# Eight-bit exponents begin in the fifth batch, context rows asked for on ScalarE's queue, index tables behind the rows of x, only padding columns cleared

## The chip, the cores and the metric

The kernel runs on one core of a Trainium2 chip. The core has TensorE (PE, matrix products; its weight loads are listed as PEld), VectorE (DVE), ScalarE (ACT), GpSimd (POOL) and SyncE (SP, which here only issues DMAs). ACT and POOL can issue DMAs as well, and all queues feed the same 16 DMA engines. The metric is the time of one execution on the device in microseconds (us), the median of several runs; lower is better.

## The reference

The input is x, 8 sequences of 56 tokens of width 256, with a context of 8 x 1500 rows of width 256. Every stage is added to x after a layer norm:

```python
x = x + window_attention(ln(x), ctx, ids)     # 16 heads of 128, each token sees 9 context rows around its id
x = x + gelu_ffn(ln(x))                       # 256 -> 1024 -> 256, values rounded to steps of 0.1
x = x + masked_attention(ln(x), ctx, mask)    # one head over 1500 rows
x = x + mixture_of_experts_1(ln(x))
x = x + linear_attention(ln(x), ctx)          # relu features of keys, summed over 1500 rows, 16 heads
x = x + fp8_ffn(ln(x))                        # weights and values rounded to eight-bit floats
x = x + full_attention(ln(x), ctx)            # 16 heads of 128 over 1500 rows
x = x + mixture_of_experts_3(ln(x))
```

For the eight-bit layer each weight row is divided by its peak / 448, and each element is rounded to an eight-bit float: its exponent bits give the unit that it is rounded to.

## The kernel before, in words

The program is a list of stages, each a block in which every engine has its own instruction list, written out by hand; semaphores order them within a block, and a barrier of all engines ends it. So a stage ends when its last engine is done, POOL too, and the order of the instructions on each engine is that of the code.

**Stage 1, `window_attention` (lines 293 to 790).** SP issues in this order: the identity, the odd rows of x (`load_rows`, which waits until DVE has cleared `x_rows`), `w_kvc_t`, `w_kr2`, `w_dq`, `w_key`, `w_qr`, `rope_q` (L403 to L408), the six small index tables `seg_k`, `win_k`, `seq_row`, `seg_r`, `win_r`, `diag` (L411), `w_uv_t` and `w_o` (L413). ACT issues the even rows of x, `w_uq_t` and `w_uk_t` (L600). DVE does the layer norm, waits for all six tables, computes from them the rows to gather (`rows_at`, L692 to L694) and the mask (to L702), and then, for each of 8 pairs of heads, rotates the query products that PE left in PSUM (`rope_a` L711, `rope_b` L713, sums into `q_cat` L717). PE makes the products of a pair (L473, L475) in one of two sets of banks and for the third pair on waits for the rotation of the pair before the last; it waits for `w_qr` and `rope_q` before the first. ACT copies the rest of the products into `q_cat` (L616). POOL gathers context rows for each sequence (L426) into `got`, those of the first two as soon as `rows_at` is known. After the rotations PE turns the gathered rows of sequence 0 (L500); DVE clears `lat` (L723), the 8 x 512 columns that take the mixed values of all heads and padded tokens (56 tokens of each sequence in 64 columns), and copies its third of the turned rows to `got_t` (L730), ACT the other two thirds (L631); PE needs all three for the keys (`project`, L510, L513). Then the eight sequences follow in a software pipeline over PE, ACT, DVE and POOL.

**Stage 3, `memory_attention_and_features` (lines 902 to 1349).** A loop over the 8 sequences (batches 0 to 7). In each, PE makes keys (L1060), values (L1075), key features (L1093) and sums of features x values (L1116) for 12 tiles of 125 context rows, two tiles to a round; ACT applies relu (L1194); DVE splits keys (L1303), masks values (L1314) and adds up features, one instruction per tile (L1328, L1332), for which PE waits at the end of the batch (`key_sums`, L1127). Even batches hold the mixing of the masked attention, odd ones the scores of the next pair. Beside it, the weights of the eight-bit layer are prepared, 14 tiles (12 of 256 columns, 2 of 704): in batch 4 DVE finds the peak of each row (`peaks`), in batches 5, 6 and 7 it scales 5, 5 and 4 tiles and takes their exponent bits (`exponents`, `find_exponents`, L1548, L1549), one tile after every second feature tile; POOL rounds each tile in 6 instructions (`round`, L1558 to L1563) when its exponents are there. These roundings are the last work in POOL's list of the stage, and are first used in stage 6.

**Stage 7, `full_attention` (lines 1796 to 2336).** The 16 heads' queries are made first, in 4 turns of 4 heads (`turns` = 4, `WS` = 4). The weights of a head (256 KB) go to one of 4 slots (`weights`, L1871); a slot is asked for again when DVE has split its last contents (`w_lo_ready`, L2199). ACT's part of a turn is, per head, the upper half of the split of the weights two heads ahead (`split_weights`, L2094, which waits for that slot's DMA) and the copy of the head's product (`queries`, L2103). In turn 0, ACT and DVE also split the turned context of sequence 0 (`split_turned`, in two halves), which frees the buffer `raw`; the context rows of sequence 0 (1500 KB, 125 rows of 12 KB) then go to the same buffer. `context_rows(0)` asks for them in SP's list after the weights of turns 1 and 2 and before those of turn 3. They are needed after turn 3 (`split_rows`, L2088). The attention itself follows, with context for each sequence from SP.

## Time and profile before

| what | value |
|---|---|
| median of the runs | 1631.23 us (1630.98 to 1632.68) |
| profiled execution, its own time | 1632.84 us |
| its span | 1631.0 us |
| PE busy | 1495.8 us (92%) |
| PE weight loads busy | 1274.0 us (78%) |
| DVE busy | 1039.8 us (64%) |
| ACT busy | 721.5 us (44%) |
| POOL busy | 206.2 us (13%) |

Times in the views are counted from the span's start. A row of a timeline has the start, the duration (of all xN instructions of the row together, the first start to the last end), the engine (a "q" behind it means that the instruction only issues a DMA), the line and operation, output <- inputs, and in brackets how long the engine stood idle before it and what released it. The stages begin at about 0, 149 (the rounded feed-forward layer), 192 (memory attention), 548 (mixture of experts), 687, 725, 780 (full attention) and 1465 us.

### The profile page before, as it was taken

To read this page: it belongs to the slowest core of one execution; us is meant where nothing else is said; L and a number is where in the kernel's file an instruction comes from. 1 tells how busy PE (TensorE), PEld (TensorE's weight loads), DVE (VectorE), ACT (ScalarE), POOL (GpSimd) and SP (SyncE) were. 2 spreads that over 40 slices of the span, in tenths; PEclk is the share of its full clock that TensorE was granted. 3 is DMA by queue.
4 is the path that set the end of the run, shared out by engine and by line. 5 is a ranking of instruction groups with operands and counts; after the bars stand their busy time and mean duration, and the time that the engine had idled before them with its cause. 6 is when DMAs were issued, how large, how long until landed. Compare 5 with 4: busy or idle time off the path is not lost. (4 is left out here: it accounts for less than half of the span.)

```text
span 1631.0 us, 29120 instructions
## 1 busy us (share of the span) xinstructions
PE 1495.8 (92%) x11301; PEld 1274.0 (78%) x11306; DVE 1039.8 (64%) x1517; ACT 721.5 (44%) x1275; POOL 206.2 (13%) x210
## 2 busy tenths in 40 slices
PE   6897899999999499887789999999999999888998
PEld 3565677878788389765578999999999899787997
DVE  6684577779898566537665555555555555476665
ACT  2462254545454244332334444454444444454453
POOL 3420030000588400000000000000000000000000
PEclk9998899999999699989989999999999999998999
DMA  5213242121200233100320011011110120024331
GB/s 177 69 47 128 61 140 114 44 115 44 114 2 2 84 100 113 49 1 0 113 88 17 39 71 45 39 38 39 53 62 39 39 64 1 27 61 128 113 117 52
DMA packets 27784, 108.09 MB, mean 66 GB/s; under 512 B 5670, under 2 KB 7846, under 8 KB 23142
## 3 DMA queue, kind: packets, MB, share of 16 engines
q1 hardware_dynamic: 24198, 96.93, 17.6%
q0 software_dynamic: 2624, 7.77, 1.7%
q8 instruction: 83, 1.36, 0.4%
q10 hardware_dynamic: 848, 1.77, 0.3%
q14 instruction: 31, 0.25, 0.0%
HBM read 106.00 MB, written 0.46 MB: 65 GB/s over the span
## 5 line engine op out<-in xcount | busy, mean ns | idle before, releaser
L1995 PE MATMUL psum<-a_r_hi,a_p_store 125*128 125x256 f32 x1344 | 259.4, 279 | 1.5 <-issue 0.8
L2148 ACT CAST a_p_store<-psum 125x512 fp32r<-125x512 f32 x168 | 98.5, 586 | 288.4 <-PE psum L2011 286.3
L1995 PEld LDWEIGHTS psum<-a_r_hi,a_p_store 125*128 125x128 f32 x1344 | 216.0, 188 | 8.0 <-issue 1.0
L2282 DVE TENSOR_TENSOR a_p_store<-psum,a_p_store 125x512 fp32r<-125x512 f32 x168 | 116.2, 691 | 160.4 <-ACT a_p_store L2148 160.4
L1995 PE MATMUL psum<-a_r_lo,a_p_store 125*128 125x256 f32 x672 | 186.5, 278 | 0.0
L1194 ACT ACTIVATE c_feat<-psum 125x512 f32<-125x512 f32 x192 | 99.2, 603 | 96.7 <-PE psum L1093 94.5
L1995 PEld LDWEIGHTS psum<-a_r_lo,a_p_store 125*128 125x128 f32 x672 | 126.8, 189 | 6.3
L1972 PE MATMUL psum<-a_t_hi,a_q_hi 128*128 128x500 f32 x336 | 130.1, 443 | 0.1
L1332 DVE SCALAR_TENSOR_TENSOR c_w_all<-c_feat,c_mask_now,c_w_all 125x1024 f32<-125x1024 f32 x88 | 116.6, 1325 | 20.7 <-ACT c_feat L1194 17.6
L2260 DVE TENSOR_REDUCE a_neg_max<-psum 128x1 f32<-128x1500 f32 x56 | 96.4, 1721 | 26.3 <-DVE a_inv L2274 19.6
L2011 PE MATMUL psum<-ident,a_prob 128*125 128x128 f32 x672 | 101.7, 273 | 3.4 <-DVE a_p_store L2282 3.1
L1972 PE MATMUL psum<-a_t_lo,a_q_hi 128*128 128x500 f32 x336 | 103.9, 391 | 0.0
L1972 PE MATMUL psum<-a_t_hi,a_q_lo 128*128 128x500 f32 x336 | 103.7, 390 | 0.0
L2441 PE MATMUL psum<-m_x_hi,m_w_hi 128*128 128x448 f32 x256 | 96.4, 377 | 2.6 <-DVE m_prod L2562 2.4
L1911 POOL COPY a_q_tile<-a_q_all 128x256 f32 (+1 forms) x56 | 30.2, 540 | 541.8 <-DVE a_q_lo L2236 483.9
L2441 PE MATMUL psum<-m_x_lo,m_w_hi 128*128 128x448 f32 x256 | 95.9, 374 | 0.0
L2441 PE MATMUL psum<-m_x_hi,m_w_lo 128*128 128x448 f32 x256 | 95.8, 374 | 0.0
L2011 PEld LDWEIGHTS psum<-ident,a_prob 128*125 128x125 f32 x672 | 87.7, 187 | 5.5 <-issue 4.0
L2131 ACT ACTIVATE a_prob<-psum,a_neg_max 128x1500 f32<-128x1500 f32 x56 | 85.2, 1521 | 7.1 <-DVE a_neg_max L2260 7.1
L2562 DVE TENSOR_TENSOR m_prod<-m_gate_silu,psum 128x448 f32<-128x448 f32 x64 | 39.7, 621 | 75.2 <-ACT m_gate_silu L2515 75.1
L2456 PE MATMUL psum<-m_w_hi,m_hid_hi 128*128 128x256 f32 x256 | 73.1, 286 | 8.6 <-DVE m_hid_lo L2618 8.6
L2515 ACT ACTIVATE m_gate_silu<-psum 128x448 f32<-128x448 f32 x64 | 34.8, 544 | 91.1 <-PE psum L2441 91.1
(351 smaller groups left out, 3621.3 us busy)
## 6 DMA issues: line engine op xcount, KB each, us to landing
m_w<-in_m_pack SPq DMA_DIRECT2D x64, 448.0 KB, 3.3
c_ctx_t<-in_ctx_t SPq DMA_DIRECT2D x8, 1500.0 KB, 7.0
c_ctx_r<-in_ctx_r SPq DMA_DIRECT2D x8, 1500.0 KB
a_raw<-in_ctx_t SPq DMA_DIRECT2D x8, 1500.0 KB
a_raw<-in_ctx_r SPq DMA_DIRECT2D x8, 1500.0 KB
a_w<-in_a_w SPq DMA_DIRECT2D x32, 256.0 KB, 2.7
w_o<-in_w_o SPq DMA_DIRECT2D x1, 2048.0 KB, 11.9
f_w<-in_f_w SPq DMA_DIRECT2D x2, 1024.0 KB, 6.8
```

Of the source, the lines that this page charges most:

```text
L1194: act.activation(feat[:, u % 2, x, h, :], ps[0:KP, bank_of(u, 2 * x + h), :], ACT.Relu) \
L1332: dve.scalar_tensor_tensor(feat_sum[:, :, :], feat[:, u % 2, x, :, :], mask_now[:, t + x:t + x + 1], feat_sum[:, :, :], ALU.mult, ALU.add) ...
L1972: ins = pe.matmul(ps[:, 3 * (x % 2) + k, 0:KN], q[:, x % 2, c, :], t[:, b, c, k * KN:(k + 1) * KN], start=(m == 0), stop=(m == len(product ...
L1995: ins = pe.matmul(ps[:, 7, 0:D], p[:, t, :], v[:, t, :], start=(t == 0 and m == 0), stop=(t == KT - 1 and m == 2))
L2011: ins = pe.transpose(ps[0:KP, 6, y * P:(y + 1) * P], prob[:, x % 2, t * KP:(t + 1) * KP], core.ident[:, :])
L2131: act.activation(prob[:, x % 2, :].rearrange("p (k n) -> p k n", k=3), ps[:, 3 * (x % 2):3 * (x % 2) + 3, 0:KN], ACT.Exp, bias=neg_max[:, ...
L2148: act.copy(p_hi[:, 4 * u:4 * u + 4, :].rearrange("p t n -> p (t n)"), ps[0:KP, 6, :]).then_inc(p_hi_ready, 1)
L2260: dve.tensor_reduce(neg_max[:, x % 2:x % 2 + 1], ps[:, 3 * (x % 2):3 * (x % 2) + 3, 0:KN], AXIS.XY, ALU.max, negate=True).then_inc(maxed, 1)
L2282: dve.tensor_tensor(p_lo[:, p4, :].rearrange("p t n -> p (t n)"), ps[0:KP, 6, :], p_hi[:, p4, :].rearrange("p t n -> p (t n)").bitcast(F32 ...
L2441: ins = pe.matmul(packed(ps[:, 2 + 2 * k + s % 2, 0:TOK]), wt[:, s, at], tok(xt, c), start=(c == 0 and m == 0), stop=(c == DC - 1 and m == 2))
L2456: ins = pe.matmul(ps[:, t // 2, (t % 2) * D:(t % 2 + 1) * D], h[:, s % 2, t * P:(t + 1) * P], wt[:, s, 4 * P:4 * P + D], start=(first and ...
L2562: dve.tensor_tensor(prod[:, s % 2, :], gate_silu[:, s % 2, :], ps[:, 4 + s % 2, 0:TOK], ALU.mult).then_inc(product, 1)
```

## The change

- In `window_attention` SP asks for the six index tables right behind the rows of x, ahead of `w_kvc_t` and all other weights. The clearing of the whole of `lat` between the rotations and `turned_table(0)` is gone; in its place DVE clears only the 8 padding columns of each sequence, ahead of its wait for the rows of x.
- In `memory_attention_and_features` the peaks are found in batch 3 and the exponents in batches 4, 5 and 6; batch 7 has neither.
- In `full_attention` the first context rows are asked for by ACT, after its part of turn 0, behind waits for both halves of the split of the turned context; SP asks for the weights of all turns in one loop.

```diff
@@ -400,15 +400,15 @@
         def _(sp):
             sp.dma_start(core.ident[:, :], dram["c_ident"]).then_inc(core.const_ready, DMA)
             load_rows(sp, 1)
+            for dst, src in ((seg_k, "seg_k"), (win_k, "c_win_k"), (seq_row, "c_seq_row"),
+                             (seg_r, "seg_r"), (win_r, "c_win_r"), (diag, "c_diag")):
+                sp.dma_start(dst[:, :], dram[src]).then_inc(idx_in, DMA)
             sp.dma_start(w_kvc_t[:, :], dram["w_kvc_t"]).then_inc(fold_in, DMA)
             sp.dma_start(w_kr2[:, :], dram["w_kr2"]).then_inc(fold_in, DMA)
             sp.dma_start(w_dq[:, :, :], dram["w_dq"]).then_inc(down_in, DMA)
             sp.dma_start(w_key[:, :, 0:KVC], dram["w_kvc"]).then_inc(fold_in, DMA)
             for dst, src in ((w_qr, "w_qr"), (rope_q, "c_rope_q")):
                 sp.dma_start(dst[:, :, :], dram[src]).then_inc(query_in, DMA)
-            for dst, src in ((seg_k, "seg_k"), (win_k, "c_win_k"), (seq_row, "c_seq_row"),
-                             (seg_r, "seg_r"), (win_r, "c_win_r"), (diag, "c_diag")):
-                sp.dma_start(dst[:, :], dram[src]).then_inc(idx_in, DMA)
             for dst, src in ((w_uv_t, "w_uv_t"), (w_o, "w_o")):
                 sp.dma_start(dst[:, :, :], dram[src]).then_inc(out_in, DMA)
 
@@ -685,6 +685,7 @@
             dve.memset(core.x_rows[:, :, :], 0.0).then_inc(zeroed, 1)
             dve.memset(core.minus_half[:, :], -0.5).then_inc(halves, 1)
             link(dve.memset(core.idle[:, :], 0.0))
+            link(dve.memset(lat[:, :, :].rearrange("p j (b s) -> p j b s", b=B)[:, :, :, S:SP], 0.0))
             dve.wait_ge(x_loaded, DMA * B)
             core.ln_vector(dve, link, k_ln)
             dve.wait_ge(idx_in, DMA * 6)
@@ -719,8 +720,6 @@
                                       rope_b[r, :].rearrange("p (n q) -> p n q", q=GQ), ALU.add) \
                         .then_inc(q_rot, 1)
                     dve.wait_ge(q_rot, 2 * j + k + 1)
-
-            link(dve.memset(lat[:, :, :], 0.0))
 
             def turned_table(b):
                 if b >= B:
@@ -1337,8 +1336,8 @@
 
             for b in range(B):
                 n, second = b // 2, b % 2
-                sequence(b, each_tile={B - 4: peaks, B - 3: exponents(0), B - 2: exponents(EXPONENTS),
-                                        B - 1: exponents(2 * EXPONENTS)}.get(b))
+                sequence(b, each_tile={B - 5: peaks, B - 4: exponents(0), B - 3: exponents(EXPONENTS),
+                                        B - 2: exponents(2 * EXPONENTS)}.get(b))
                 if b + 1 < B:
                     split_context(b + 1, (b + 1) % 2)
                 if not second:
@@ -1887,10 +1886,8 @@
                 for s in range(WS):
                     sp.wait_ge(w_lo_ready, Z + (i - 1) * WS + s + 1)
                     weights(i * WS + s, s)
-            with sp.Fori(1, turns - 1) as i:
+            with sp.Fori(1, turns) as i:
                 next_weights(i)
-            context_rows(0)
-            next_weights(turns - 1)
             with sp.Fori(1, B) as b:
                 context_turned(b)
                 context_rows(b)
@@ -2121,6 +2118,9 @@
             split_weights(1, 0, 1)
             act.wait_ge(cleared, 2)
             turn(0, first=True)
+            act.wait_ge(t_hi_ready, Z + 2)
+            act.wait_ge(t_lo_ready, Z + 2)
+            act.dma_start(raw_r, dram["ctx_r"][0]).then_inc(raw_in, DMA)
             with hinted_loop(act, 1, turns - 1) as i:
                 turn(i)
             turn(turns - 1, last=True)
```

## Rows read from the trace of the kernel before

**Rows 1.** Timeline of DVE in stage 1 (start, us, what, idle before and releaser).

```profile
17.41 0.24 DVE L692 TENSOR_SCALAR row_f<-seg_k,win_k 126x32 f32<-126x32 int32 x1 [5.09 <-DMA diag<-in_c_diag]
...
24.29 0.62 DVE L711 TENSOR_TENSOR rope_a<-psum,rope_q 128x448 f32<-128x448 f32 x1
...
30.58 0.63 DVE L711 TENSOR_TENSOR rope_a<-psum,rope_q 128x448 f32<-128x448 f32 x1 [1.07 <-PE psum L475]
...
48.01 3.47 DVE L723 MEMSET lat<- 128x4096 f32 x1 [0.92 <-DVE q_cat L717]
```

**Rows 2.** Timeline of SP's queue, ACT and PE in the same stretch.

```profile
7.56 0.42 SPq L408 DMA_DIRECT2D rope_q<-in_c_rope_q  x1
...
21.75 1.08 ACT L616 COPY q_cat<-psum 64x448 f32<-64x448 f32 x2 [2.14 <-PE psum L475]
...
48.69 1.06 ACT L631 COPY got_t<-psum 128x504 f32<-128x504 f32 x2 [1.79 <-PE psum L500]
...
52.26 3.61 PE L510 MATMUL psum<-got_t,w_key 128*128 128x504 f32 x4 [3.60 <-DVE got_t L730]
```

**Rows 3.** List of DMA issues, first 60 us (last column: us from issue to landing).

```profile
rope_q<-in_c_rope_q SPq DMA_DIRECT2D x1, 56.0 KB, 8.7
```

**Rows 4.** PE's four matmuls (length, busy us by engine, granted clock, DMA share, GB/s).

```profile
52.20:55.80 3.60, 3.54 (x5) 1.18 (x5) 0.00 (x1) 0.00 (x0) 2.30 (x3) 0.53 0.49 147
```

**Rows 5.** Stretches of stage 3, batches 2 to 7 (columns as in rows 4).

```profile
286.40:328.60 42.20, 41.83 (x528) 35.00 (x524) 32.38 (x37) 23.40 (x39) 0.00 (x0) 1.00 0.15 46
328.60:368.40 39.80, 39.69 (x491) 31.78 (x489) 29.58 (x36) 19.14 (x32) 0.46 (x1) 1.00 0.28 114
368.40:411.10 42.70, 41.92 (x528) 34.90 (x524) 38.48 (x51) 23.41 (x39) 0.00 (x0) 1.00 0.13 44
411.10:451.60 40.50, 40.04 (x491) 31.82 (x489) 34.01 (x45) 19.13 (x32) 24.49 (x18) 1.00 0.28 113
451.60:494.70 43.10, 42.03 (x528) 34.98 (x524) 39.33 (x48) 23.40 (x39) 36.90 (x33) 1.00 0.01 2
494.70:535.30 40.60, 36.18 (x470) 30.79 (x468) 32.42 (x42) 17.05 (x31) 32.68 (x26) 0.98 0.01 1
```

**Rows 6.** Timeline: the last rounding, and DVE's first instruction of two stages.

```profile
192.35 0.38 DVE L210 BATCH_NORM_AGGREGATE mean_var<-bn 128x2 f32<-128x6 f32 x4 [1.26 <-PEq L808]
...
508.78 2.04 POOL L1558 TENSOR_SCALAR q_w_rows_hi<-q_w_rows_hi 128x256 f32<-128x256 f32 x1 [5.87 <-DVE q_w_rows_hi L1549]
...
548.25 0.48 DVE L2549 MEMSET m_comb<- 128x512 f32 x1 [12.29 <-PEq L918]
```

**Rows 7.** Waits from 494 to 560 us (in total, times, longest).

```profile
PE psum L1127 <- DVE c_w_all L1332: 1.9, 1, 1.9
```

**Rows 8.** Timeline of SP's queue and ACT in stage 7.

```profile
814.28 0.30 SPq L1881 DMA_DIRECT2D a_raw<-in_ctx_r  x1
...
815.30 0.53 ACT L2103 CAST a_head_hi<-psum 128x448 fp32r<-128x448 f32 x1 [0.54 <-PE psum L1937]
...
820.18 0.53 ACT L2103 CAST a_head_hi<-psum 128x448 fp32r<-128x448 f32 x1 [0.60 <-PE psum L1937]
830.59 0.62 ACT L2094 CAST a_t_hi<-a_w 128x512 fp32r<-128x512 f32 x1 [9.87 <-DMA a_w<-in_a_w]
...
844.64 0.53 ACT L2103 CAST a_head_hi<-psum 128x448 fp32r<-128x448 f32 x1 [1.91 <-PE psum L1937]
```

**Rows 9.** The weight slots' DMAs issued from 812 to 820 us.

```profile
DMA to landing us min/median/max: 2.6/12.8/14.6
```

**Rows 10.** DMA from 896 to 912 us: busy tenths in 40 slices; SP's queue.

```profile
DMA  0000000801123333222233332312333323123000
...
q1 hardware_dynamic: 130, 1.54, 23.7%
```

**Rows 11.** DMA queues from 6 to 8 us: packets, MB, share (q10 ACT, q1 SP).

```profile
q10 hardware_dynamic: 67, 0.41, 71.6%
q1 hardware_dynamic: 59, 0.05, 16.9%
```

## The prediction, made before the changed kernel was run

> **What bounds the kernel now.** I read the page first: TensorE (PE) is busy for 92% of the 1631.0 us, so a gain has to come from places where PE stands still or is late. I looked for those in the three stages that the diff touches, from the front of the program to the back.
>
> The first stage, window attention, I read in the timeline. VectorE (DVE) stands for 5.09 us until the last index table lands, starts on the tables at 17.41 and rotates the first query only at 24.29; later it clears all of `lat` in 3.47 us and only then copies the first gathered table [rows 1]. The same stretch for the other queues and engines says what was ready by then: ScalarE (ACT) copies the first query products at 21.75 and the gathered rows at 48.69, and PE goes on only at 52.26, after DVE's copy [rows 2]. The list of DMAs tells how long a request in the middle of the first burst takes to land [rows 3], and one stretch shows the clock that PE was granted after its wait [rows 4].
>
> The third stage, memory attention, I read batch by batch, in stretches cut at PE's first key product of each batch [rows 5]: PE is the bound in all of them, except at the end of the last. The timeline of that end is the biggest find: the last four weight tiles reach GpSimd (POOL) at 508.78, and the next stage's first DVE instruction comes at 548.25, after 12.29 us idle, so DVE had finished at 535.96; between two other stages such a gap is 1.26 [rows 6]. The waits of that batch name what held PE before it ended [rows 7].
>
> In full attention the timeline shows ACT waiting 9.87 us for a weight slot behind the 1500 KB of context rows [rows 8], the weights' landing times show 2.6 us without and 14.6 us with that transfer ahead [rows 9]. Two DMA views serve to price its move: the rows' transfer alone [rows 10], and two hardware queues at work at once [rows 11].
>
> All stages follow each other through barriers, so I add what each gives.
>
> **Part 1, index tables behind the rows of x, and the memset.** SP issues the six tables where `w_kvc_t` stood, and the six weight requests 6 × 0.47 = 2.8 us later, the spacing being that of rope_q and its successor (7.56 and then some 0.47 each) [rows 2]. Landing of the tables: rope_q needs 8.7 us in this burst [rows 3]; the last table issued at about 6.9 lands by 15.6 at the latest, and I take 14. DVE's work on the tables takes 24.29 − 17.41 = 6.88 us [rows 1], so it ends at 20.9 (at worst 22.5), and the first products are there at 21.75 [rows 2]: a gain of 2.5 us (at worst 1.8). The weights behind: rope_q lands at 7.56 + 8.7 = 16.3 now; the same bytes are ahead of it plus the tables, and the tables, last in line, landed at 17.4 [rows 1], so rope_q lands at about 17.4 to 19.1, and PE needs it two matmul groups before 21.75, at 19.2. So no loss, but with almost no margin. The gathers start earlier and are not waited for until the rotations are over.
>
> The rotations themselves: the third one starts 1.07 us late [rows 1], because PE, whose buffers were full while DVE was late, came back slow. With DVE starting at 21.75 PE waits some 2.5 us less there, I expect no fall of the clock, and this gap goes: 1.1 us. Bounds 0 and 1.4 (the smaller gaps after it). I take 1.1.
>
> The memset: DVE clears until 48.01 + 3.47 = 51.48, then copies `got_t`, for which PE waits 3.60 us, until 52.26 [rows 1, 2]. Without it DVE copies beside ACT, ACT is done with its two copies at 48.69 + 1.06 = 49.75, and PE starts at 49.8: 2.5 us. Then four matmuls took 3.61 us at a granted clock of 0.53 [rows 2, 4]; after a wait of 1.1 us in place of 3.6 I expect a clock of 1.0, under which they take half: 1.8 us (bounds 0 and 1.8). The new memset clears 512 of 4096 columns, 3.47/8 = 0.43 us, and stands where DVE waits for the rows of x; without that cover it would cost its 0.43.
>
> Sum of part 1: 2.5 + 1.1 + 2.5 + 1.8 = 7.9 us; with both clock terms missing 5.0; with the tables at their worst 4.3. What follows is a chain between PE and DVE that moves as a whole, and POOL's gathers for later batches, started by it, move with it.
>
> **Part 2, eight-bit exponents a batch earlier.** The rounding of the last four tiles starts 508.78 − 494.70 = 14.1 us after the start of its batch [rows 5, 6] and, the barrier says, lasts until about 548: 40 us. One batch earlier it starts at 451.6 + 14.1 = 465.7 and ends at about 506, 30 us before DVE's last sum. Hence DVE sets the stage's end, and the gap shrinks from 12.29 to 1.26: 11.0 us (bounds 10 and 12).
>
> The batches [rows 5]: plain ones take 42.2 (even) and 39.8 (odd). The peaks made an even one 42.7, so +0.5; exponents with POOL at work made an odd one 40.5 and an even one 43.1, so +0.7 and +0.9. Now: batches 3 to 7 take 39.8 + 42.7 + 40.5 + 43.1 + 40.6 = 206.7. Then: 40.3 (odd with peaks), 43.1, 40.7 (POOL is now busy through it), 43.1, and the last without either. In the last, PE is busy 36.18 of 40.6 us: 4.4 idle, where a plain batch has 0.1. Of these 1.9 is one wait for DVE's last sum [rows 7], with POOL at work beside it; with smaller ones of the kind I let 2.3 go and leave the rest to the closing hand-over between PE and ACT: 38.3. Sum 205.5, a gain of 1.2 us (bounds −1.5, if the added work costs 0.7 more in each of four batches, and 3.0).
>
> Restart of the next stage: PE will stand still for 11 us less, but still longer than the 3.60 us after which it was slow above [rows 2, 4], so I count no gain of clock (bounds 0 and 2).
>
> **Part 3, context rows on ACT's queue.** Now: heads go by every (820.18 − 815.30)/2 = 2.44 us. ACT's last copy of a head comes at 844.64; six heads after the one at 820.18 it would come at 834.8. The stall, slow clock included, costs 9.8 us [rows 8]. With the rows, asked for at 814.28 now, out of SP's queue all of it can go.
>
> ACT's request comes after the fourth head, at about 815.30 − 4 × 2.44 = 805. Its issue (0.3 to 0.4 us, as SP's in [rows 8]) lies in ACT's waits for PE. It waits for DVE's split of the turned context, two heads old by then; were that late, the split of weights 6 and the copy of head 4 would be queued behind it, and PE waits for both.
>
> But the transfer now runs beside the weights 8 to 11. Alone it had 130 packets in 16 us × 16 engines × 23.7% = 60.7 engine-us, 0.47 us a packet, and a busy share of about 0.3 for 12 us [rows 10]: some five engines with 25 packets each. How do two queues share an engine? In the first burst ACT's queue moved 67 packets with 0.41 MB while SP's moved 59 with 0.05 MB [rows 11]: equal packets, not equal bytes. So each 2 KB row of weights waits for one 12 KB row of context: eight pairs of 0.47 + 0.08 and some overhead, 4.7 us instead of 0.7, and a landing of 6.6 instead of 2.6 [rows 9]. Weights 12 were asked for at 830.6 − 14.6 = 816.0 and, without the stall, needed half a head after the copy at 820.18, at 821.4 [rows 8, 9]: 5.4 us of lead, and some 0.5 that ACT has to spare. Counted back by heads, weights 8 are asked for at 806.3, land at 812.9 and are needed at 812.2: late by 0.7. Weights 9 are served behind them, land 4.7 later at 817.6 and are 3.0 late; 10 lands at about 821.3, as the transfer ends, 4.3 late; 11 no more than that. The loss is 4.3, the net gain 9.8 − 4.3 = 5.5 us. Bounds: 9.8, if the weights don't feel it, and 2.6 (below).
>
> The Trainium skill, DMA: Bandwidth & Descriptors, section Queues, rings and completion order, says that a DMA engine takes turns between its queues by whole packets of about 9 to 17 descriptors. The trace's equal counts agree with turns by packets; whether a turn is one row or a burst these counts don't tell.
>
> Sum: 7.9 + 11.0 + 1.2 + 5.5 = 25.6 us. The profiled execution took 1632.84, 1.6 above the median of the runs: 1607.2 for it, 1605.6 for the median.
>
> **The rivals.**
> - *The weights don't feel the context rows* (they slip through between its packets): +4.3, 1601.3. For it: eleven engines have no row of it. Against it: the equal counts [rows 11]. 20%.
> - *Bursts*: an engine serves a dozen rows of one queue at a turn. Weights 8 then wait for half of the transfer, 6 us, and 9 for the other half, 7.2 late in all: 1608.5. For it: nothing in the rows excludes it. 12%. This is what the quoted rule of the Trainium skill would give here.
> - *The clock of the first stage stays low, or the tables land late*: 5.0 or 4.3 in place of 7.9: 1608.5 to 1609.2. 13%.
> - *Peaks and exponents in fuller batches cost 0.7 more each*: 1608.3. 8%.
> - *POOL still ends last*: its rounding would have to be 30 us longer. The 11 us stay: 1616.6. 3%.
> - *Slower than before*: DVE and POOL together hold up PE in batches 3 to 6. It needs more than (25.6 + 3.3)/4 = 7.2 us a batch, where 0.9 is the most seen [rows 5]. 2%.
>
> **How the numbers follow.** The forecast as summed has 40%, with a range of its own of 1603 to 1608.5; 2% is for what I don't see. 1599 to 1611 holds all cases but the last two, and a doubling of two of the small ones. A measurement of this kernel tells a change from none at about 0.2% (3.3 us). Faster 0.96, same 0.02, slower 0.02.
>
> **What would show it.** First rotation at about 21.8, PE's key projection at about 44.4 for 52.26 and at full clock; POOL's rounding over at about 500 by the new clock; a gap of about 1 us ahead of the fourth stage; the last batch at 38.3; in full attention weights 8 to 10 landing after 6 us or more and ACT's waits of 1 to 2 us for them, none of 9.87. The prediction is wrong if those weights land in 3 us or in 10, if PE is still granted 0.5 at the key projection, or if a batch from 3 to 6 is over 1 us longer than its pattern.

## The result, and the profile after

The changed kernel took 1611.09 us (median of four runs, 1607.40 to 1613.48), the kernel before beside it 1631.95: 20.9 us faster, ratio 0.987, 95% interval 0.9849 to 0.9891. The forecast was 1605.6, with a range of 1599 to 1611. The sign was right; the gain is 4.7 us smaller than the 25.6 forecast and stands at the range's edge: 1611.09 is 0.1 us above it, while a gain of 20.9 us is 0.7 us inside it (1631.23 - 1611 = 20.2). The profiled execution took 1612.09 us, with a span of 1610.3 against 1631.0.

I cut both spans at the same instructions. (`key_sin` is DVE's first instruction on the products of the key projection, `m_comb` its first of the fourth stage.) All times are starts in the two timelines; "forecast" is the gain that the prediction gave the stretch.

| stretch | before | after | gain | forecast |
|---|---|---|---|---|
| start to PE's first transposes | 11.49 | 10.22 | 1.3 | 0 |
| from there to the first `key_sin` | 46.32 | 42.60 | 3.7 | 7.9 |
| to stage 3's first key product | 135.26 | 134.05 | 1.2 | 0 |
| stage 3, batches 0 to 2 | 135.54 | 134.37 | 1.2 | 0 |
| batches 3 to 7, to DVE's last sum | 207.36 | 208.88 | -1.5 | 1.2 |
| gap ahead of `m_comb` | 12.28 | 0.53 | 11.7 | 11.0 |
| to ACT's copy of the fourth head (stage 7) | 255.83 | 255.02 | 0.8 | 0 |
| fourth to sixteenth head | 40.56 | 39.54 | 1.0 | 5.5 |
| sixteenth head to the end | 786.36 | 785.09 | 1.3 | 0 |

The sum is 20.7. Of it 4.5 us (first, third, fourth and seventh row) lie where no edit is. Kernels of the experiments whose code there is the old one show most of it too (first transposes at 10.3 to 10.6 in three of the first four, batch 0 at 52.3 us instead of 53.5), so the profiled execution of the kernel before was itself behind at those places. That helped the forecast by chance: 16.2 us stand against its 25.6, and without those 4.5 us the time would have been clearly outside the range.

**Stage 1.** Timeline of the changed kernel, PE, DVE and ACT, as in [rows 1, 2] (the numbers of DVE's lines are one higher).

```profile
10.22 1.94 PE L234 MATMUL psum<-ident,xn_rows 128*128 128x128 f32 x8 [10.22 <-DVE xn_rows L216]
13.57 5.38 PE L450 MATMUL psum<-w_uk_t,w_uq_t 128*96 128x64 f32 x32 [1.41 <-DMA w_uk_t<-in_w_uk_t]
14.98 0.24 DVE L693 TENSOR_SCALAR row_f<-seg_k,win_k 126x32 f32<-126x32 int32 x1 [3.94 <-DMA diag<-in_c_diag]
...
25.05 1.09 ACT L616 COPY q_cat<-psum 64x448 f32<-64x448 f32 x2 [2.14 <-PE psum L475]
25.15 0.62 DVE L712 TENSOR_TENSOR rope_a<-psum,rope_q 128x448 f32<-128x448 f32 x1 [3.31 <-PE psum L475]
...
30.43 0.62 DVE L712 TENSOR_TENSOR rope_a<-psum,rope_q 128x448 f32<-128x448 f32 x1
...
48.92 1.96 PE L510 MATMUL psum<-got_t,w_key 128*128 128x504 f32 x4 [1.15 <-ACT got_t L631]
```

And one stretch of it (columns as in [rows 4]):

```profile
48.90:50.90 2.00, 1.98 (x5) 0.77 (x6) 0.00 (x0) 0.00 (x0) 1.39 (x3) 1.00 0.34 97
```

The tables are in at 14.98 and DVE is done with them at 21.84, 0.9 us later than the forecast's 20.9 and within its worst case of 22.5. But the first products are there at 25.05 instead of 21.75: now DVE stands 3.31 us for PE. PE waited 1.41 us for `w_uk_t`, and its 32 products of it took 5.38 us, where they had taken 3.53. The starts of these products say why. One microsecond early and one late in the group, first of the kernel before, then of the changed one (columns: PE, PEld, clock, DMA share, GB/s):

```profile
13.30:14.30 1.00, 1.00 (x8) 1.00 (x7) 1.00 1.09 195
15.00:16.00 1.00, 1.00 (x15) 1.00 (x14) 1.00 1.14 297
```

```profile
14.00:15.00 1.00, 1.00 (x8) 1.00 (x8) 1.00 1.04 237
17.00:18.00 1.00, 1.00 (x9) 1.00 (x8) 1.00 0.99 244
```

In the kernel before the products start 160 ns apart until about 14.7 us and 85 ns apart from there on; in the changed kernel all are 160 ns apart. The 1.00 in the clock column says nothing here: the trace's first record of a granted clock begins at 14.66 us in the kernel before and at 21.04 in the changed one, and the view prints 1.00 where there is no record. The step in the spacing stands at the first record, and 160 to 85 ns is about the ratio of the key projection at a granted clock of 0.53 and of 1.00 (3.61 to 1.96 us). So I read PE as having run at the lower of its two levels, 1.2 GHz, until the first record and at 2.4 GHz behind it; in the changed kernel that record comes 6.4 us later.

The third rotation has no gap any more. The memset is gone and the key projection takes 1.96 us at a granted clock of 1.00, where it had 3.61 at 0.53 [rows 4].

**Stage 3.** The same stretches as in [rows 5], batches 3 to 7, cut again at PE's first key product:

```profile
321.24:362.90 41.66, 39.84 (x490) 31.82 (x489) 35.02 (x49) 19.73 (x33) 1.37 (x1) 1.00 0.27 108
362.90:406.47 43.57, 42.13 (x524) 34.95 (x524) 39.77 (x50) 22.82 (x38) 26.41 (x20) 1.00 0.12 42
406.47:446.61 40.14, 39.91 (x491) 31.80 (x489) 33.75 (x43) 19.14 (x32) 32.12 (x28) 1.00 0.30 116
446.61:491.11 44.50, 42.34 (x528) 34.91 (x525) 40.98 (x46) 23.41 (x39) 38.68 (x29) 1.00 0.01 2
491.11:530.12 39.01, 35.60 (x470) 30.45 (x468) 28.43 (x36) 17.06 (x31) 14.26 (x9) 0.99 0.01 1
```

Its end in the timeline, POOL's last rounding and DVE's last sum and first instruction of the next stage, answers to [rows 6]:

```profile
503.77 2.26 POOL L1562 TENSOR_TENSOR q_wd_rows<-q_wd_rows,q_wd_rows_hi 128x704 f32<-128x704 f32 x1
...
529.94 0.18 DVE L1293 COPY kv_sums<-psum 64x8 f32<-64x8 f32 x1
530.65 0.48 DVE L2549 MEMSET m_comb<- 128x512 f32 x1 [0.54 <-PEq L917]
```

POOL is done 24 us before DVE, and the gap is gone. But batch 3, which now has the peaks, is 1.4 us longer than forecast, and batch 6 also 1.4: in it DVE is busy 40.98 of 44.50 us. What ends batch 3 is one wait (PE's waits, 321 to 363 us):

```profile
PE psum L1059 <- DVE c_t_lo L1233: 1.7, 1, 1.7
```

**Stage 7.** Timeline of ACT and its queue, as in [rows 8]:

```profile
785.67 0.53 ACT L2100 CAST a_head_hi<-psum 128x448 fp32r<-128x448 f32 x1 [0.98 <-PE psum L1934]
785.81 0.30 ACTq L2123 DMA_DIRECT2D a_raw<-in_ctx_r  x1
793.05 0.62 ACT L2091 CAST a_t_hi<-a_w 128x512 fp32r<-128x512 f32 x1 [6.85 <-issue]
...
798.20 0.62 ACT L2091 CAST a_t_hi<-a_w 128x512 fp32r<-128x512 f32 x1 [3.14 <-DMA a_w<-in_a_w]
...
804.36 0.62 ACT L2091 CAST a_t_hi<-a_w 128x512 fp32r<-128x512 f32 x1 [4.71 <-DMA a_w<-in_a_w]
```

The stall of 9.87 us is now three. The last two are waits for weights 8 and 9, which landed 10.1 and 14.1 us after they were asked for. The first, 6.85 us, ended by "issue", means that the profile shows nothing that ACT waited for: weights 6 had landed at 782.7, and PE was done with their slot at 788. ACT's own request does not hold it up either. The instructions of its loop over the heads, which do no work on the engine, are in the list for that line:

```profile
L2124 ACTq MOVE  x1: 29/29/29, 786.2 to 786.2; - x1
L2124 ACTq BRANCH_PREFETCH_HINT  x1: 40/40/40, 792.8 to 792.8; - x1
```

The first of them runs right behind the request, the second 6.6 us later. What it waits for shows in the list of DMA queues for the single microsecond from 790 to 791. q14 carries instructions:

```profile
q1 hardware_dynamic: 89, 0.17, 52.5%
q10 hardware_dynamic: 8, 0.10, 31.3%
q14 instruction: 1, 0.01, 3.1%
```

From 786 to 790 no instruction packet moves. The packet of 8 KB starts at 791.00, 4.8 us behind the MOVE, takes 0.50 us, and ACT goes on 1.3 us after its end. In the first experiment, without the early rows, the same packet starts 1.1 us behind the MOVE and ACT goes on 1.1 us after its end, so that it stands 2.42 us in all.

The count of packets also says how weights and context rows shared the engines. A head's weights are 128 rows of 2 KB. Of weights 8, asked for at 788.09, 88 rows had moved by 791.0; the other 40, those on the five engines that the context rows keep busy, began only between 792 and 793, by the count. From then on the two queues take turns one for one (q10 has the context rows, q1 the weights), five of each in most half microseconds:

```profile
q10 hardware_dynamic: 28, 0.34, 27.7%
q1 hardware_dynamic: 26, 0.05, 4.7%
```

This is the list from 793.5 to 796.5 us. Weights 8 landed at 798.18, weights 9, queued behind them, at 804.34.

### The profile page after: what moved, and what is told of

It is laid out like the page before. It is cut to its first block and busy times, and to the rows that moved or that the text cites. A ratio compares the mean times of both kernels' runs of the same rounds, so it can differ in the third digit from the quotient of the medians.

```text
span 1610.3 us, 29139 instructions
## 1 busy us (share of the span) xinstructions
PE 1495.3 (93%) x11306; PEld 1271.2 (79%) x11306; DVE 1039.9 (65%) x1517; ACT 721.6 (45%) x1275; POOL 211.8 (13%) x210
## 3 DMA queue, kind: packets, MB, share of 16 engines
q10 hardware_dynamic: 978, 3.31, 0.6%
## 5 line engine op out<-in xcount | busy, mean ns | idle before, releaser
L1331 DVE SCALAR_TENSOR_TENSOR c_w_all<-c_feat,c_mask_now,c_w_all 125x1024 f32<-125x1024 f32 x88 | 117.7, 1337 | 20.2 <-ACT c_feat L1193 17.1
```

What stands on the lines that cost most here:

```text
L1331: dve.scalar_tensor_tensor(feat_sum[:, :, :], feat[:, u % 2, x, :, :], mask_now[:, t + x:t + x + 1], feat_sum[:, :, :], ALU.mult, ALU.add) ...
```

## The experiments

Every kernel was timed beside the kernel before, whose own median lay between 1628.5 and 1632.0 us on the different occasions. The ratio given with each time is that of the kernels timed together; it differs from the quotient of the two medians by up to 2.6 us. Because executions of one kernel differ by up to 10 us here, I read the mechanism from stretches of the profiles and use the times as a second witness. By their ratios b2, b3 and b4 can't be told from the changed kernel (0.987, 0.9849 to 0.9891), the intervals of c1, c2 and c3 still overlap with its, by a little, and d1's lies below it.

**a1: the third part undone.**

```diff
-            with sp.Fori(1, turns) as i:
+            with sp.Fori(1, turns - 1) as i:
                 next_weights(i)
+            context_rows(0)
+            next_weights(turns - 1)
...
-            act.wait_ge(t_hi_ready, Z + 2)
-            act.wait_ge(t_lo_ready, Z + 2)
-            act.dma_start(raw_r, dram["ctx_r"][0]).then_inc(raw_in, DMA)
```

> The changed kernel with its third part undone: SyncE asks for the context rows again, ahead of the weights of heads 12 to 15, and ScalarE's request is gone. Theory one (the third part gave little, because its rows now hold up ScalarE and the weights of heads 8 and 9): the stretch from the fourth head's copy to the sixteenth's takes 40.5 us as in the kernel before, against 39.5 in the changed kernel, and the time is 1612.1 (1611.1 + 1.0). Theory two (the third part gave the 5.5 us of the forecast, and the missing time is elsewhere): 1616.6.

Measured: 1615.65 us, ratio 0.9919 (0.9903 to 0.9934); the stretch from the fourth to the sixteenth head took 41.16 us. By the stretch this is theory one: the third part gave 1.6 us there, not 5.5. But 1.4 us more came after the sixteenth head (785.1 against 786.5), 3.0 us in all between the two profiles. The time does not bear theory one out: 1615.65 is nearer to theory two's 1616.6 than to 1612.1, 4.6 us above the changed kernel in medians and 8.0 by the ratios. What the third part gave in all is shown no closer than 3 to 8 us; that the stretch for which the 5.5 were forecast gave 1.6 is what the profiles show. The stretches there, first of a1, then of the changed kernel at the same place, 437 us behind the sixteenth head's copy:

```profile
1264.00:1266.00 2.00, 2.00 (x6) 1.75 (x7) 0.61 (x2) 1.28 (x2) 0.00 (x0) 0.50 0.00 0
```

```profile
1262.00:1264.00 2.00, 2.00 (x14) 1.80 (x14) 0.94 (x3) 1.32 (x2) 0.00 (x0) 1.00 0.00 0
```

In both PE has just waited some 2 us; in one the granted clock falls to 1.2 GHz, in the other it stays at 2.4. It falls there in all six kernels whose rows go through SP's queue, and in none of the eight others. Why it falls in one group and not in the other, 440 us after the stretch that differs, stayed open.

**a2: the second part alone**, the two lines of `each_tile` put into the kernel before.

```diff
-                sequence(b, each_tile={B - 4: peaks, B - 3: exponents(0), B - 2: exponents(EXPONENTS),
-                                        B - 1: exponents(2 * EXPONENTS)}.get(b))
+                sequence(b, each_tile={B - 5: peaks, B - 4: exponents(0), B - 3: exponents(EXPONENTS),
+                                        B - 2: exponents(2 * EXPONENTS)}.get(b))
```

> The kernel before with only the second part, the exponents begun in the fifth batch. If the two profiles can be subtracted, the gap ahead of m_comb falls from 12.29 to 0.5 us (11.8) and the last six batches give up to 1.2 more: 1631.9 - 12.6 = 1619.3. Rival: VectorE's batches with GpSimd beside them grow by about as much as the last ones shrink and more, so that less than 10 us is left: above 1622.

Measured: 1617.53 us, 12.7 less than before, ratio 0.9933 (0.9917 to 0.9949). By the ratio that is 10.9 us. The gap ahead of `m_comb` is 0.54 us. Batches 3 to 7 take 41.59, 43.56, 40.12, 44.51 and 39.29 us: 209.1, as in the changed kernel and 1.7 more than the 207.4 of the kernels without this part. So the batches cost something and gave nothing; the gap is all of the gain, and 11.7 - 1.7 = 10.0 us is near the ratio's figure.

**a3: the memset alone.**

```diff
+            link(dve.memset(lat[:, :, :].rearrange("p j (b s) -> p j b s", b=B)[:, :, :, S:SP], 0.0))
             dve.wait_ge(x_loaded, DMA * B)
...
-            link(dve.memset(lat[:, :, :], 0.0))
```

> The kernel before with only the clearing of lat moved ahead and cut to the padding columns. Theory one: 2.5 us of the memset and, because TensorE then waits less ahead of the key projection, 1.7 us of clock come back there: key_sin 4.2 us earlier, 1627.7. Theory two: the clock stays at its lower level in that projection as long as the gap in the rotations is there: 2.5 us, 1629.4.

Measured: 1625.23 us, 5.0 less, ratio 0.9971 (0.9956 to 0.9986). `key_sin` comes 42.81 us after the first transposes instead of 46.32, and the key projection takes 1.96 us, although the rotations are as before, gap included. Theory one, in this profile. It did not come out so every time: of the eleven profiles without the large memset ten have the projection at 1.00, but in c2, after the same wait of 1.15 us, it took 3.61 us again:

```profile
44.80:48.40 3.60, 3.60 (x5) 1.23 (x6) 0.00 (x0) 0.00 (x0) 2.69 (x4) 0.54 0.47 119
```

In the three profiles with the memset it is at 0.5 each time. So the shorter wait makes the full clock there likely, and what else decides it stays open.

**a4: the tables alone**, asked for behind `load_rows(sp, 1)`.

> The kernel before with only the six tables asked for right behind the rows of x. The forecast's terms: 2.5 + 1.1 = 3.6 us, 1628.3, with the query products at TensorE still done by 21.8 us. By the profile of the changed kernel: the products come at 25, the first rotation at 25.1 instead of 24.3, the last ends 0.9 us earlier than before, 1631.0. If the late products are no work of the tables, the products come at 21.8 and the first rotation near 22.

Measured: 1629.30 us, ratio 1.0001 (0.9990 to 1.0012): nothing. The last pair of `q_cat` sums begins 34.61 us after the first transposes; before it was 34.33, in a2 34.07, in a3 34.92. `w_uk_t` was 1.19 us late at PE, the 32 products took 5.38 us, and the first products came at 24.80.

But the slow products are not all the tables' work. In a2, whose stage 1 is that of the kernel before, PE's timeline has a wait of only 0.16 us; the line below is the first part of the group, 10 of 32:

```profile
12.46 1.86 PE L450 MATMUL psum<-w_uk_t,w_uq_t 128*96 128x64 f32 x10 [0.16 <-DMA w_uk_t<-in_w_uk_t]
```

Its 32 products took 5.38 us too, all 160 ns apart, its first clock record begins at 19.85 us, and its first query products came at 23.90, not at 21.75. A kernel with the tables in the old place hides that: its mask is ready only at about 24.

**b1: the early rows asked for by SyncE**, one `context_rows(0)` between the weights of head 7 and of head 8.

> The changed kernel with the early request for the context rows issued by SyncE, between the weights of head 7 and of head 8, instead of by ScalarE. In the changed kernel ScalarE stood 6.85 us after its request with nothing shown that it waited for. Theory one (it waits for its own loop's instructions, whose two packets lie behind the 12 KB packets of the rows): it stands about as long here, 5 to 7 us ahead of the split of head 6's weights, though it asks for nothing. Theory two (its own request holds it up): 2.5 us or less here, as in the kernel before. In both the weights of head 8 land with or after the rows, some 12 to 15 us after they are asked for, and the stretch from the fourth head's copy to the sixteenth's is 40 to 42 us.

Measured: 1614.12 us, ratio 0.9924 (0.9900 to 0.9947), the stretch 40.79 us. ACT stood 2.66 us, which is what theory two expected. But the condition for theory one wasn't met: the rows lay behind head 7's weights in the same queue, and the instruction packet started at 781.94, 0.05 us after the very first row, when only two rows had begun. The list of queues for that microsecond:

```profile
q1 hardware_dynamic: 78, 0.15, 46.8%
q14 instruction: 1, 0.01, 5.4%
```

Then ACT stood 10.02 us for weights 8, behind the rows. So b1 alone decides nothing between the two.

**b2: ACT's request cut into partitions 0 to 119 and 120 to 124**, `raw_r[0:120]` and `raw_r[120:KP]`.

> The changed kernel with ScalarE's request for the context rows of the first sequence cut into partitions 0 to 119 and 120 to 124, so that the large part is not shared out over 5 of the 16 DMA engines. Theory one (what the third part lost is lost to 5 engines that are full for 12 us): the rows land in 5 to 7 us, ScalarE stands at most 3.5 us ahead of head 6's weights, the weights of heads 8 and 9 land in under 6 us, the stretch from the fourth head's copy to the sixteenth's is 35 to 36 us instead of 39.5, and the time falls by 3 to 4.5 us against the changed kernel. Theory two (it is the 12 KB packets as such, on whatever engines): ScalarE's wait and the landings stay above 8 us, and the stretch above 38.

Measured: 1609.96 us, ratio 0.9889 (0.9871 to 0.9907). ACT's timeline:

```profile
789.71 0.35 ACTq L2125 DMA_DIRECT2D a_raw<-in_ctx_r  x1
798.72 0.62 ACT L2092 CAST a_t_hi<-a_w 128x512 fp32r<-128x512 f32 x1 [9.03 <-issue]
```

The list of queues from 790 to 797 us:

```profile
q10 hardware_dynamic: 116, 1.43, 93.3%
q1 hardware_dynamic: 18, 0.03, 2.2%
q14 instruction: 1, 0.01, 0.5%
```

Both theories missed in part. The rows take about 15 of the 16 engines now (93.3%), and 116 of the 125 move in these 7 us; the last ended at 799.5, 10.2 us after the request. The instruction packet started only at 796.45, late in the burst, and ACT stood 9.03 us instead of 6.85. No weights were late afterwards, and the stretch was 38.30.

**b3: ACT's request in three pieces** of four row groups, 4 KB a packet.

```diff
-            act.dma_start(raw_r, dram["ctx_r"][0]).then_inc(raw_in, DMA)
+            for t in range(0, KT, 4):
+                act.dma_start(raw_r[:, t:t + 4, :], dram["ctx_r"][0][:, t:t + 4, :]) \
+                    .then_inc(raw_in if t + 4 == KT else raw_part, DMA)
```

> The changed kernel with ScalarE's request cut into three, of four of the twelve row groups each, so that a packet is 4 KB instead of 12 KB; each still goes to 5 engines. Theory one (the other queues lose one large packet's time for each packet of theirs): ScalarE stands 4 us or less instead of 6.85, the weights of head 9 land in 7 to 9 us instead of 14.1, and the stretch is 36.5 to 38 us. Theory two (the five engines' bytes are what counts): landings and stretch stay within 0.7 us of the changed kernel's 39.5.

Measured: 1607.08 us, ratio 0.9869 (0.9846 to 0.9892). The weights asked for beside the transfer (8 to 11) landed in 6.6, 7.6, 7.5 and 7.1 us instead of 10.1, 14.1, 8.1 and 6.6, and the stretch fell to 35.70, below theory one's 36.5: theory one for the weights. ACT still stood 6.78 us ahead of weights 6, theory two for that stop. The two losses are separate. By its ratio the kernel is no faster than the changed one; the gain is in the stretch alone.

**b4: the tables behind `w_dq`**, three requests later.

> The changed kernel with the six tables asked for behind w_dq instead of ahead of w_kvc_t. In all kernels with the tables right behind the rows of x TensorE's products of w_uk_t began 3.1 to 3.5 us after its first transposes, in those without at most 2.1 us, and what the tables won at VectorE was lost again: the last rotation ended 35.4 to 36.2 us after the first transposes in every one of them. Theory one (the tables hold up w_uk_t): here the products begin 1.7 to 2.1 us after the transposes, the mask is ready about 13 us after them, the first rotation begins there and the last ends 34 us after them: 2 us gained. Theory two (w_uk_t's landing varies by itself): products at 3 us or later, and the end at 35.4 to 36.2 again.

Measured: 1608.41 us, ratio 0.9878 (0.9859 to 0.9897). Products 1.73 us after the transposes, first rotation at 13.15, last pair of sums at 32.94, 1.8 us earlier than in the changed kernel: theory one, by its numbers. But b1 and, below, c1 have the tables in front and show 1.73 as well, and sums at 33.02 and 32.76. Over all profiles the products began 3.1 to 4.1 us after the transposes in five of the seven kernels with the tables in front, and never after more than 2.1 in the seven others. So the tables make a late `w_uk_t` likely, not certain, and a part of b4's gain may be its draw.

**c1: the rows asked for by GpSimd** behind its first copy.

```diff
+                if x == 0:
+                    pool.wait_ge(t_hi_ready, Z + 2)
+                    pool.wait_ge(t_lo_ready, Z + 2)
+                    pool.dma_start(raw_r, dram["ctx_r"][0]).then_inc(raw_part, DMA)
+                    pool.sem_inc(raw_in, DMA)
```

> The changed kernel with the early request for the context rows issued by GpSimd, behind its first copy of query columns, about 4.5 us later than ScalarE's request was and so after ScalarE has entered its loop. Theory one (an instruction packet queued behind the rows' 12 KB packets held up ScalarE): head 6's weights are split 2.8 to 3.2 us after the fourth head's copy, as in the kernels without the early rows, instead of 7.4; the weights behind still wait for the rows, so the stretch from the fourth to the sixteenth head's copy is 35 to 36.5 us instead of 39.5, and the time falls by 3 to 4.5 us against the changed kernel. Rival (ScalarE waits for its own request or for head 6's weights): the split comes 7 us after the copy again. Second rival (what GpSimd's queue makes of the rows is slower or in smaller packets): the split is early, but the stretch differs.

Measured: 1603.65 us, ratio 0.9845 (0.9825 to 0.9864). Timeline of ACT and POOL:

```profile
784.09 0.53 ACT L2106 CAST a_head_hi<-psum 128x448 fp32r<-128x448 f32 x1 [0.98 <-PE psum L1939]
787.03 0.63 ACT L2097 CAST a_t_hi<-a_w 128x512 fp32r<-128x512 f32 x1 [2.41 <-PE psum L1949]
...
788.74 0.75 POOL L1915 DMA_DIRECT2D a_raw<-in_ctx_r  x1
...
799.98 0.62 ACT L2097 CAST a_t_hi<-a_w 128x512 fp32r<-128x512 f32 x1 [4.13 <-DMA a_w<-in_a_w]
```

ACT enters its loop without a stop, 2.94 us after the fourth head's copy. The stretch is 33.03, better than theory one had said, because of the second rival: from POOL's queue the same rows used all 16 engines. The list of queues from 791 to 795 us:

```profile
q0 software_dynamic: 75, 0.92, 101.2%
q1 hardware_dynamic: 1, 0.00, 0.0%
```

The rows landed in 10.6 us. During those 4 us the weights moved nothing (q1's one packet has 0.00 MB), but the burst is short, and ACT waits once, 4.13 us.

**c2: c1 with three pieces, and the tables behind `w_dq`.**

> The changed kernel with the tables asked for behind w_dq and the context rows asked for by GpSimd in three pieces. If the three effects seen apart add up (tables later 1.8 us, ScalarE not held up 4.4 us, smaller packets 3.9 us), the stretch from the fourth to the sixteenth head's copy is 31 to 33 us, and the time is 1611.1 - 1.8 - 4.4 - 3.9 = 1601. If the packets of GpSimd's queue are cut otherwise than those of the other queues anyway, the pieces give nothing on top: 1605.

Measured: 1602.96 us, ratio 0.9837 (0.9819 to 0.9854), its profiled execution 1600.99. The stretch is 32.20, 0.8 less than in c1, the pieces landed in 6.6 us (median). The stretch is as forecast for effects that add up; the median lies midway between the two theories' 1601 and 1605 and decides nothing. The pieces add little where the packets go to all engines.

**c3: ACT's loop written out, the request in three pieces behind the fifth head**, tables behind `w_dq`.

> The changed kernel with the tables asked for behind w_dq, ScalarE's loop over the heads written out, and its request for the context rows, in three pieces, behind the fifth head's copy. ScalarE has no loop to enter there. Theory one (the loop's instructions were what it waited for): no stop of ScalarE beyond 2.5 us after the request unless straight code too is fetched behind the rows, and a stretch of 31 to 33 us, time 1601 to 1603. If straight code is fetched the same way, one stop of 4 to 7 us comes somewhere in the 12 us after the request, and the stretch is 35 to 37 us.

Measured: 1604.13 us, ratio 0.9839 (0.9818 to 0.9859), stretch 34.92. ACT's timeline:

```profile
788.13 0.54 ACT L2101 CAST a_head_hi<-psum 128x448 fp32r<-128x448 f32 x1 [1.04 <-PE psum L1934]
788.19 5.83 ACTq L2121 DMA_DIRECT2D a_raw<-in_ctx_r  x3
794.12 0.62 ACT L2092 CAST a_t_hi<-a_w 128x512 fp32r<-128x512 f32 x1 [5.45 <-issue]
```

Straight code is fetched too: one stop of 5.45 us, with an instruction packet from 791 to 792 us. It falls between ACT's first and second piece, at 788.19 and 793.35, so the loop as such isn't what matters. c1 does not clear ACT's own request, which is gone there; what clears it is the MOVE, which ran right behind the request in the changed kernel and in b2, b3 and b4. Where the rows are in flight at that place the instruction packet starts late, and ACT goes on the same short time after it:

| kernel | rows asked for ahead of it | packet starts, us behind the MOVE (c3: the request) | ACT goes on, us after the packet's end |
|---|---|---|---|
| before, a1 to a4 | no | 1.1 | 1.0 to 1.1 |
| c1, c2, d1 | no, later | 1.1 to 1.3 | 1.1 |
| b1 | no row moving yet | 1.1 | 1.0 |
| changed, b3, b4 | ACT, 5 engines | 4.8, 3.9, 4.3 | 1.3 |
| b2 | ACT, 15 engines | 6.4 | 1.4 |
| c3 | ACT, 5 engines | 3.7 | 1.2 |

I count the cause as shown: ACT stands until a packet with its next instructions has come, and with the rows in flight that packet comes 2.5 to 5.3 us later. That it stands in line behind the rows on an engine that both use is the reading that fits; the records of packets don't name the engine.

**d1: c2 with 22 matmuls on zeros** at PE ahead of its first transposes.

```diff
+            pe.wait_ge(core.dve_step, 1)
+            core.keep_busy(pe, 22)
             pe.wait_ge(core.const_ready, DMA)
             core.ln_tensor(pe, k_ln)
```

> The kernel with the tables behind w_dq and GpSimd's request for the rows, and with 22 matmuls on a tile of zeros at TensorE ahead of its first transposes, so that it is not idle for its first 10 us. In three of the eleven profiles so far TensorE's 32 products of w_uk_t took 3.5 to 3.7 us and its query products were ready 10.3 to 10.4 us after the first transposes, in the other eight, one with the first stage of the kernel before unchanged, 5.3 to 5.4 us and 12.9 us or later. Theory one (which of the two it is depends on what TensorE did before): the transposes themselves take under 1.94 us, the 32 products 3.7 us or less and the last rotation ends 30.3 us after the first transposes begin, as in the best profile, in this one too; the median falls by 1 to 2 us against 1602.96. Theory two (it is chance from execution to execution): 5.3 us again in most, no change of the median.

Over all thirteen profiles at that time the short products stand in 3 and the long ones in 10; the first clock record begins at 13.7 to 14.7 us in the 3 and at 19.0 to 23.9 in the 10. Measured: 1598.72 us (1597.61 to 1604.99), ratio 0.9821 (0.9796 to 0.9847). PE's timeline:

```profile
2.74 7.06 PE L227 MATMUL psum<-idle 128*128 128x512 bf16 x22 [2.74 <-DVE idle L689]
10.44 1.31 PE L234 MATMUL psum<-ident,xn_rows 128*128 128x128 f32 x8 [0.63 <-DVE xn_rows L216]
11.59 2.86 PE L452 MATMUL psum<-w_uk_t,w_uq_t 128*96 128x64 f32 x32
```

The transposes take 1.31 us instead of 1.94, the products 2.86, the last pair of sums begins at 29.12, and `key_sin` comes at 47.45, 10.4 us earlier than before. The first clock record begins at 7.11 us, within the matmuls on zeros, and the products are 85 ns apart from the first on. Theory one, with one profile for it. The median is 4.2 us below that of c2, but by the ratios (0.9821 and 0.9837) it is 2.6, and the intervals overlap: that d1 is faster than c2 is not shown. In the profiles `key_sin` comes 2.9 us earlier than in c2, counted from the transposes, and 1.65 of that is c2's slow key projection. By median and ratio d1 is the fastest version found: 31.8 us below the kernel before (29 by the ratio), 12.4 below the changed one (8 by the ratios).

## Why the prediction was right or wrong

- **The gap ahead of the fourth stage, 11.0 us.** Right: 11.7, the bulk of the whole gain. POOL's rounding ended at 506.0 by the new clock, 6 us later than said, which cost nothing: 24 us of cover were left.
- **The memset, 2.5, and the clock at the key projection, 1.8.** Right: from the last pair of sums to `key_sin` 4.1 us less (11.99 to 7.89), and a3 shows both without the tables. The clock term rests on more than the wait: c2 lost it once more.
- **Tables, 2.5 us.** The step that failed is "the first products are there at 21.75". That number came from [rows 2], one execution, and it was a lucky one: PE reached its higher clock at 14.66 us there, and with the same code a2 reached it at 19.85 and had its products at 23.90. The forecast took the products' time as fixed and had no term for the clock at the start. In the changed kernel 1.4 us more were lost to `w_uk_t`. "No loss, but with almost no margin" looked at `rope_q` alone, while `w_uk_t` is on ACT's queue, in which the six requests don't stand. It landed at 13.5 to 14.7 us in five of the seven kernels with the tables in front and at 12.6 or earlier in all others; that the requests hold it up on the shared engines is what this suggests, not more.
- **The gap in the rotations, 1.1 us.** It went, with the smaller ones: first rotation to last pair of sums 19.8 us for 21.5. But the first one came 2.1 us later, counted from the transposes, and both terms together gave -0.4 instead of 3.6.
- **Batches 3 to 7, 1.2 us.** The sign was wrong: -1.5, the low bound given. (The forecast's 206.7 for the kernel before ends 0.7 us ahead of DVE's last sum; to that sum it is 207.4.) The step: peaks in an odd batch were priced like those in an even one (+0.5); they cost 1.9 (41.7 against 39.8), because DVE's split of the next batch's context then ends 1.7 us after PE wants it. The last exponents with DVE busy 92% of the batch cost 1.4 more than in the pattern; the last batch gave 2.2 (41.2 to 39.0) where 2.3 was said.
- **Context rows, 9.8 - 4.3 = 5.5 us.** Mis-sized in one term and blind in another. Weights 8 and 9 landed after 10.1 and 14.1 us, not 6.6 and 8.9. One row of weights for one of context, read from [rows 11], held once both were being served (26 to 28 from 793.5 to 796.5 us). What the forecast lacked is the wait ahead of that: the first rows of weights 8 on the five busy engines came 4 to 5 us after the request, where those on the other engines came after 1.7. Those 2 to 3 us more are most of the 3.5 by which weights 8 missed the forecast, and weights 9 stood behind them. Why the first rows wait so long no run here shows. One for one isn't general either: in c1, with the rows on all 16 engines, the weights moved nothing for 4 us. In 4 KB packets the landings fell to about 7, so the size of a packet counts. The rule of the Trainium skill that stood as a rival (DMA: Bandwidth & Descriptors, section Queues, rings and completion order: an engine changes queues only after some 9 to 17 descriptors) would, by the rival's 7.2 us, have had weights 9 land some 13 us after the request (an estimate); the 14.1 measured are nearer to that than to the forecast. The turns of one row in the trace speak against it, the long first wait for something like it. And I did not have ACT's instructions on the list: the request was costed with what is queued behind it on ACT, not with what the rows hold up for every queue of those engines. Without that stop b3's 35.70 would be some 31 us, by an estimate (its stop is 4.4 us longer than c1's wait); c2 has 32.2.
- **Luck.** By the two profiles the time reached the edge of the range only because the kernel before was 4.5 us behind where nothing was edited. The gap and the memset with its clock gave what was said; the tables with the rotations, the batches and the context rows gave -0.4, -1.5 and 1.0 us (2.3 with what came after the sixteenth head) instead of 3.6, 1.2 and 5.5. Of the three signs that the prediction named for being wrong two came: weights landed in 10 us and more, and batches 3 and 6 were 1.4 us over their pattern.
- **That PE restarts no faster after the gap** stands: granted clock 0.50 for the first 12 us of the fourth stage, before and after.

## What to carry to other kernels

A large transfer on an idle queue isn't free: here it held up what shared its DMA engines, and that included the instructions of an engine that was about to jump or to run on into code it didn't have yet. Ask for it after the jump, in rows of a few KB, and read the queue list microsecond by microsecond when an engine stands with "issue" as the only reason. Where a clock column prints 1.00 at the start of a program, look at how far apart the matmuls start before you believe it. A start time from one profile is one draw: a step that moves work up against it needs the other execution's value too, and work added to a batch has to be priced in the batch's own parity, by the engine that it fills.

## What the runs showed that I had not expected

- The 32 products of `w_uk_t` took 2.86, 3.5 to 3.7 or 5.3 to 5.4 us, and the place of the first clock record tells these apart in all fourteen profiles: ahead of the products (7.11 us, d1), within them (13.7 to 14.7, three profiles), behind them (19.0 to 23.9, ten). Why the same code has it now at 14.66, now at 19.85 no run here shows; with 7 us of matmuls on zeros in front it came at 7.11, in one profile.
- The same 1500 KB of rows over 125 partitions: from ACT's queue 12 KB packets on about five engines, some 0.11 MB a microsecond (0.34 MB in the 3 us above); from GpSimd's queue on all 16, 0.23 MB a microsecond. With all 16 in use a packet took 0.86 us (4 us x 16 x 1.01 / 75), on five 0.47 [rows 10], so the wider spread is twice as fast, not three times, and the weights get even less of a turn: none of their rows in 4 us in c1, at most 18 packets in 7 us in b2.
